# Inputs of the delta rule: the order of turning, projections, sums and turning back on TensorE

### Which function is being tuned?

```python
q = _silu(_causal_dwconv(x @ Wq, conv_q)).reshape(B, L, H, DK)
k = _silu(_causal_dwconv(x @ Wk, conv_k)).reshape(B, L, H, DK)
v = _silu(_causal_dwconv(x @ Wv, conv_v)).reshape(B, L, H, DV)
beta = jax.nn.sigmoid(x @ Wb)
# and, inside the delta rule
q = q * rsqrt(sum(q * q) + eps); k = k * rsqrt(sum(k * k) + eps); v = v * beta
```

### Which lines change?

On TensorE the tokens of sequences 0 and 1 are turned ahead of the loop, and those of b + 2 at the end of iteration b, where b + 1 was turned at the start of it. The v projection follows those of k and q; the sums of b - 1 come behind it, ahead of turn_back. On ScalarE the copies of the turned tokens (`keep_hT`) are placed in the same manner.

```diff
             turn(0)
+            turn(1)
             for b in range(B):
-                if b + 1 < B:
-                    turn(b + 1)
                 pe.wait_ge(hT_ready, b + 1)
                 if b:
                     pe.wait_ge(tapped, (b - 1) * 9 + 8)
                 project(kq_bank[:, 0, :], b, 1)
                 project(kq_bank[:, 1, :], b, 0).then_inc(kq_done, 1)
                 if b:
-                    sums(b - 1)
                     pe.wait_ge(tapped, b * 9)
                 project(v_bank[:, :], b, 2).then_inc(v_done, 1)
                 if b:
+                    sums(b - 1)
                     turn_back(b - 1)
                 if b >= 2:
                     spread_scale(b - 2)
+                if b + 2 < B:
+                    turn(b + 2)
             sums(B - 1)
...
             keep_hT(0)
+            keep_hT(1)
             for b in range(B):
                 n = b % 3
-                if b + 1 < B:
-                    keep_hT(b + 1)
                 act.wait_ge(kq_done, b + 1)
...
                 if b:
                     keep_sums(b - 1)
                     keep_back(b - 1)
+                if b + 2 < B:
+                    keep_hT(b + 2)
             keep_sums(B - 1)
             keep_back(B - 1)
```

### What did one profiled run look like?

How to read it: one execution, slowest core, us unless ns; L and a number is a source line. 1 busy time by engine, 2 the same in 40 slices (tenths; PEclk the granted TensorE clock), 3 DMA queues, 4 the chain that set the end, 5 groups by cost and what they waited for, 6 DMA issues and landing times. The chain is left out here.

```text
span 5730.0 us, 187385 instructions
## 1 busy us (share of the span) xinstructions
PE 4229.5 (74%) x73126; PEld 2510.0 (44%) x73126; DVE 3124.7 (55%) x7536; ACT 2362.1 (41%) x4503; POOL 1808.6 (32%) x2618
## 2 busy tenths in 40 slices
PE   3888888539089999994571999999657799995545
PEld 1333333328045555553460233333235588892224
DVE  4555545334256566664333777777555455506864
ACT  0444444215045455541240466666534333314433
POOL 2333333140555555541314323232011133303531
PEclk9787878669589999995785899999876699997767
DMA  2111111211100000001111111111001211170001
GB/s 65 41 43 39 43 40 34 65 45 52 38 1 2 2 2 2 2 2 37 49 52 41 44 42 43 43 42 43 4 5 54 75 45 38 21 235 27 22 13 29
DMA packets 252868, 218.42 MB, mean 38 GB/s; under 512 B 63619, under 2 KB 221252, under 8 KB 252486
## 3 DMA queue, kind: packets, MB, share of 16 engines
q1 hardware_dynamic: 244294, 196.20, 11.2%
q0 software_dynamic: 8192, 16.79, 1.0%
HBM read 139.24 MB, written 73.14 MB: 37 GB/s over the span
## 5 line engine op out<-in xcount | busy, mean ns | idle before, releaser
L691 DVE TENSOR_REDUCE l_M<-l_max_bank 128x1 f32<-128x512 f32 (+3 forms) x2048 | 1101.9, 585 | 705.7 <-PE l_max_bank L494 447.9
L650 ACT ACTIVATE l_probs<-l_exp_bank 128x1024 f32<-128x1024 f32 (+3 forms) x1024 | 878.2, 866 | 806.9 <-PE l_exp_bank L509 776.6
L488 PE MATMUL l_max_bank<-l_KS,l_QS 48*128 48x512 bf16 (+3 forms) x2048 | 649.0, 378 | 212.4 <-DVE l_M L691 152.5
L473 PE MATMUL l_out_bank<-l_probs,l_V 128*32 128x256 f32 (+2 forms) x6144 | 560.7, 445 | 27.9 <-ACT l_heads_out L608 15.8
L509 PE MATMUL l_exp_bank<-l_QS,l_KS 49*128 49x512 bf16 (+3 forms) x2048 | 474.2, 369 | 13.5 <-ACT l_probs L650 13.4
L488 PEld LDWEIGHTS l_max_bank<-l_KS,l_QS 48*128 48x128 bf16 x2048 | 166.3, 96 | 683.9 <-DVE l_M L691 566.0
L390 POOL TENSOR_SCALAR_AFFINE_SELECT l_probs<-l_probs 128x256 f32<-128x256 f32 x512 | 207.8, 409 | 625.0 <-ACT l_probs L650 615.9
L1809 DVE TENSOR_REDUCE l_M<-l_max_bank 128x4 f32<-128x512 f32 x256 | 175.7, 687 | 170.2 <-PE l_max_bank L1628 170.1
L874 POOL DMA_INDIRECT l_back<-main_sorted_out,l_index x128 | 121.7, 951 | 427.2 <-issue 413.8
L431 POOL TENSOR_TENSOR l_qk<-l_qk,l_cos 128x512 f32<-128x512 f32 x32 | 40.7, 1273 | 606.6 <-ACT l_rot L626 606.6
L1469 POOL TENSOR_TENSOR l_rms<-l_rms,l_minus_half 128x20 f32<-128x20 f32 x64 | 226.2, 3534 | 12.4 <-POOL l_rms L1466 12.4
(11 more groups left out here) (418 smaller groups left out, 10352.4 us busy)
## 6 DMA issues: line engine op xcount, KB each, us to landing
l_parts_dram<-l_parts SPq DMA_DIRECT2D x64, 384.0 KB, 2.5
l_fir_band<-in_dr_short_dram SPq DMA_DIRECT2D x16, 1024.0 KB, 5.6
l_fir_band<-in_dr_long_dram SPq DMA_DIRECT2D x16, 1024.0 KB, 8.0
l_QS<-l_parts_dram SPq DMA_DIRECT2D x128, 96.0 KB
l_KS<-l_parts_dram SPq DMA_DIRECT2D x128, 96.0 KB
l_kqv_dram<-l_in_out SPq DMA_DIRECT2D x16, 768.0 KB, 3.5
l_core_ring<-l_kqv_dram SPq DMA_DIRECT2D x48, 256.0 KB, 3.4
l_rows<-main_sorted_in SPq DMA_DIRECT2D x152, 64.0 KB, 1.8
```

The source lines that it names most:

```text
L473: last = nc.tensor.matmul(out_bank[STRIP * h:STRIP * (h + 1), q0:q1], V[:, par, kb, 4 * j + h, :], probs[:, 2 * kb + h // 2, h % 2, q0:q1] ...
L488: return nc.tensor.matmul(max_bank[:, g, 0:W[t]], QS[64 * g:64 * g + ROWS, to, i, t * P:(t + 1) * P], KS[64 * g:64 * g + ROWS, to, i, 0:W[ ...
L650: nc.scalar.activation(probs[:, n, :, Q0[kb]:T], exp_bank[:, u % 2, :, Q0[kb]:T], ACT.Exp, scale=float(D) ** -0.5).then_inc(exp_done, 1)
L691: nc.vector.reduce_max(M[:, j % 2, col:col + 1], max_bank[:, g, 0:W[t]], AX.X)\
```

### How long did it take before?

| | |
|---|---|
| median of 3 runs | 5727.28 us (5703.59 to 5736.16) |
| the profiled execution | 5731.77 us, its span 5730.0 us |
| PE, PEld busy | 74%, 44% |
| DVE, ACT, POOL busy | 55%, 41%, 32% |
| granted TensorE clock, mean | 0.841 of full speed |

### What was predicted before the run?

No engine was full; a loop of waits bound the stage, with the sums holding up v, the taps, ScalarE's Silu and the next turn. Terms 0, -35 and -14 made -49, put down as 5679 us, range 5652 to 5706.

### What happened to the run time?

New time over old: 0.9921, so faster.

The changed kernel takes 5656.45 us (median of 8 runs, 5643.45 to 5683.71), the kernel before 5715.21 us over its 8 runs. These medians lie 59 us apart. The ratio on record is 0.9921, with a 95% interval of 0.99 to 0.9941; it isn't the quotient of the two medians, and it makes 34 to 57 us less, 45 in the middle. Predicted were 49 us less and 5679.

What follows compares the result with a forecast made beforehand.

Steps and rivals of the forecast that it cites:

- The order of the engines: TensorE's turn and ScalarE's keep_hT, moved to the end of the iteration before, leave each engine's instruction order unchanged: cost 0.
- The stall: VectorE's taps no longer wait for ScalarE's copy of v: 2.35 us in 15 iterations, -35 us, bounds -27 to -35.
- The clock: With TensorE idle only 1.8 us, some turns, k and q run at the high clock: -14 us, bounds 0 to -28.
- the place of an iteration in the pattern of the clock: At TensorE's turn: a faster iteration shifts this place for the next, so both high and low starts were expected; half taken, -14.
- Always high: Rival: the shorter gap keeps TensorE's clock up through every turn, -63 us, 5664; chance 0.10.
- the prediction's doubt: On TensorE's clock: it also fell within unbroken work, so the skill's idle-gap account, a term of -28, was made a rival.
- Always low at the turn: Rival: the taps' wait goes but TensorE's turns still start at the low clock, -27 to -35 us, 5692 to 5700; chance 0.17.
- TensorE as the bound: Rival: TensorE's iteration at the low clock takes 17.31 us, all gain gone, 3 us longer, 5730; chance 0.05.
- Given back elsewhere: Rival: later stages run in other phases against the clock and return the gain, no more than noise; chance 0.06.
- The size: Whole kernel: -49 us in sum, put down as 5679 us.

Runs made afterwards that it cites:

- exchange alone: Kernel before with only the v projection put ahead of the sums, turn and keep_hT left in place; ratio 0.9913, stage 235.3 us.
- Half of the sums: Changed kernel with the first two of the four tiles' sums back ahead of v, the others behind it; stage 254.0 us.
- filled run: Changed kernel with the spreading's first four matmuls done three times, same result; stage 225.4 us.
- run with less work: Changed kernel with the spreading doing 6 of its 12 matmuls from the second sequence on; stage 245.0 us.
- runs with the sums last: Changed kernel with the sums behind turn_back and the spreading, just ahead of turn: stage 243.5 us; with the spreading's first four matmuls tripled too: 262.8.
- last experiment: Changed kernel with ScalarE's keep_back, then keep_sums, ahead of the two Silus, and the sums moved behind the spreading; stage 254.0 us.
- fastest kernel: Changed kernel with ScalarE's copies of the sums and of the turned-back v ahead of the two Silus; 5626.86 us, ratio 0.9845.

### Why was the prediction right, point by point?

*The order of the engines.* Turning two sequences ahead was put at 0 because the sequence written out is the same. Shown: 1.0001 and the old waits without the exchange, 0.9913 and the new ones with the exchange alone.

*The stall.* Put at -35 us, from the wait and from iteration 0. The wait is gone (0.4 us in the run with the exchange alone), and the taps have the spacing of iteration 0. Half of the sums gave 15.2 us of it back.

*The clock.* Put at -14, as half of 28. A slow iteration of the changed kernel takes 14.77 us, 2.30 less than the 17.07 of before, and the turn runs low in both: that is the stall, with the clock at the turn as it was. A fast one takes 2.2 less again. Of the twelve periods from the fourth turn on six are fast and one is 13.79, some 14 us in all; by the stage, 47.9 less the stall's 35.1, it is 12.8. So the size was right, and so was the price in one iteration: 14.7 less 2.14 is the 12.55 of the fast iterations.

That the term came to half is luck, though. The prediction took the half as an estimate between two ends, without knowing what sorts the iterations. It gave each of them 1.8 us of idleness, and that failed: the gap alternates, 1.52 and 3.60. A fast iteration ends TensorE's work 4.3 us sooner (8.93 against 13.26 us) in a period that is only 2.2 us shorter; the 2.1 left over are the difference of the gaps, and the next iteration begins low. That the longer gap is what costs it the clock is argued and not shown. The filled run and the run with less work went that way, but both changed TensorE's work together with its gap, and the runs with the sums last show that the gap doesn't decide by itself. The prediction's own reason, the place of an iteration in the pattern of the clock, isn't ruled out: two iterations together take the same 27.3 us each time, and in them the turns meet the clock in the same order. Which of these sets the clock at the turn stays open.

*The rivals.* "Always high" is what the filled run makes of the kernel from the fifth turn on; in the changed kernel the turns behind a gap of 3.60 us began low. From the fourth turn on, in the after and filled runs, every turn behind a gap of 0.09 to 1.97 us began high, and of those behind 3.60 us or more, none. The Trainium skill (TensorE: Matmul & The Clock Gate, "Why this matters for your kernels") says that idle gaps between bursts of matmuls drop the clock. These two runs agree with it, and it was a better guide to them than the prediction's doubt. Other runs agree in part only: with the turns moved alone, two turns began high behind 4.33 and 4.52 us, and in the last experiment three began low behind no gap. "Always low at the turn" fell: six of the changed kernel's turns from the fourth on ran high throughout, in 0.63 us, and so did k and q behind them. "TensorE as the bound" didn't come: the turn still waits for ScalarE. "Given back elsewhere" neither, as the ratio's 45 us agree with the stage's 48.

*The size.* The -49 lies between the ratio's -45 and the -59 of the medians. The time itself, 5656.45, is 23 us under the 5679 put down and only 4 above the lower end of the range. 12 of the 23 are the kernel before, which was put at 5727 by three runs and lies at 5715 over eight.

### What carries over to other kernels?

Write out the order in which an engine meets its instructions before pricing a "prefetch": moving a step from the head of an iteration to the end of the one before it moves nothing. A short instruction that three engines wait for goes ahead of long work that nobody waits for soon; the profile names the pair, as a consumer's wait for a copy whose own wait is for a matmul. After a stall is gone, look at the gaps that the faster iterations leave on TensorE: here each fast iteration of the steady part was followed by a slow one, and useless work in the gap made the stage 9.6 us shorter, in the one run of it.

### What did the runs show of the hardware that was not expected?

The layernorm of VectorE (line 2088, four instructions) takes 2.30 us in the iteration of the fastest kernel shown above, and 1.11 us in the kernel before in the iteration of the earlier trace rows, where GpSimd's widening was over at 4399.14 and the layernorm began at 4399.32. The difference lies in one instruction of the four: it takes 1.48 us, from 4381.36 to 4382.84, while GpSimd widens from 4381.30 to 4382.76; the other three take 0.33 to 0.39, as all four do in the kernel before (0.34). So one instruction is held until GpSimd is done, rather than all four being slowed. The Trainium skill (SBUF — State Buffer, "SBUF: two separate sides") says that these two engines share a pair of ports which only one of them holds at a time. The trace agrees with it. The wait makes 1.2 of the 10.39 us that bound that kernel.

Stages that no edit touches vary between executions: in the twelve profiles, one of each kernel here, the first attention took 993 to 1022 us, the long filters 142 to 157, and each mixture 431 to 433 in all but the first profile, where they took 444 and 446. The whole times of a single pair of profiles can thus be wrong by 30 us on a change worth 48.
